# A gated cross-attention and LoRA block: a new order of work on five engines, and separate homes for weights that arrive late

### What is the reference?

```python
def block(x, ctx, mask, g_xattn, g_ffn, ...):
    # attention: 4 query heads of 128, one key/value head
    q = rope(einsum('BTD,NDH->BTNH', rmsnorm(layernorm(x)), q_w)) * 128 ** -0.5
    k, v = einsum('BSD,cKDH->cBSKH', rmsnorm(ctx), kv_w)      # k is roped as well
    probs = softmax(where(mask, q @ k, FILL))
    x = x + tanh(g_xattn) * einsum('BTNH,NHD->BTD', probs @ v, out_w)
    # experts: 8 of rank 16, the top 2 by the first row of each batch
    y = layernorm(x)
    gates = softmax(top2(y[:, 0] @ router_w))
    return x + tanh(g_ffn) * (y + (y @ lora_down * gates) @ lora_up)
```

### Which lines change?

The order of work changes on all engines, in the first chunk and in the loop over chunks. A new allocation `raw_late` lies over the buffers `eT` and is given back at once; the raw weights of key and value, down, up and the transposed output move there, while the output weights stay in `xb[2]`. All of them are issued early, in `load_late()`. The first query projection waits for its operands slice by slice. In the loop, the x part of down moves from the end of a chunk behind the first transposes of the next; the next chunk's first logits, the key transposes, the weighing of the last head and the up products change places. The semaphore `x_odd_done` becomes `x_first_done`: VectorE makes the low parts of slices 0 and 1, and GpSimd those of 2 and 3.

The diff, without the hunks for the `long()` path, renamed semaphores and minor moves on VectorE in the first chunk:

```diff
@@ -98,6 +98,9 @@
         k_sin = sb("k_sin", [P, KT, HD])
         probs = sb("probs", [P, 2, T, GK])
         pT = [sb(f"pT_{p}", [P, KT, CH], F32R) for p in "hl"]
+
+        with nc.sbuf_tensor("raw_late", [P, 2, HEADS, CH], F32) as raw_late:
+            pass
         eT = [sb(f"eT_{p}", [P, HEADS, CH], F32R) for p in "hl"]
         dT = [sb(f"dT_{p}", [P, CH], F32R) for p in "hl"]
         bias = sb("bias", [P, 2, GK])
@@ -136,9 +139,10 @@
 
         flat_probs = probs.rearrange("p a t n -> p (a t n)")
         raw_q = flat_probs.rearrange("p (f k n) -> p f k n", f=2, k=KC)
-        raw_kv = xb[2][:, 0:2, :].rearrange("p t n -> p (t n)").rearrange("p (k n) -> p k n", k=KC)
-        raw_dn = xb[2][:, 2, :].rearrange("p (k n) -> p k n", k=KC)
-        raw_up = xb[2][:, 3, :]
+        raw_kv = raw_late[:, 0, 2:4, :].rearrange("p t n -> p (t n)").rearrange("p (k n) -> p k n", k=KC)
+        raw_dn = raw_late[:, 1, 2, :].rearrange("p (k n) -> p k n", k=KC)
+        raw_up = raw_late[:, 1, 3, :]
+        raw_ot = [raw_late[:, k // 2, 4 + k % 2, :] for k in range(KC)]
         raw_o = xb[2][:, :, :]
 
         seen_row = tp[0][0:1, 0:B * NG].rearrange("o (b g) -> o b g", g=NG)
...
@@ -234,26 +238,23 @@
                 for c in range(N - RING, N):
                     sp.wait_ge(stored[c % RING], 32 * (c // RING) + (final if c == N - 1 else 32))
 
-            def load_late(step):
-                if step == 0:
-                    load(raw_dn, lora_down, "dn_in")
-                    load(raw_up, lora_up, "up_in")
-                if step == 1:
-                    sp.wait_ge(s["wkv_ok"], KC)
-                    sp.wait_ge(s["wd_ok"], 1)
-                    sp.wait_ge(s["wup_ok"], 1)
-                    load(raw_o, out_w, "wo_in")
-                if step == 2:
-                    sp.wait_ge(s["wo_ok"], NH)
-                    load(raw_o, out_w_t, "wot_in")
-
             load(mask_rows[:, :], mask.rearrange("b g k -> (b g) k"), "mask_in")
             load(rms[:, :], rms_scale, "rms_in")
             load(raw_q[:, 0], q_w[:, 0], "q_in0")
             load_dims(0)
             load(raw_kv, kv_w, "kv_in")
-            sp.dma_start(gates_in[:, 0:1], g_xattn.rearrange("(o n) -> o n", o=1).to_broadcast([P, 1])).then_inc(s["g_in"], 16)
-            sp.dma_start(gates_in[:, 1:2], g_ffn.rearrange("(o n) -> o n", o=1).to_broadcast([P, 1])).then_inc(s["g_in"], 16)
+
+            def load_late():
+                load(raw_dn, lora_down, "dn_in")
+                load(raw_up, lora_up, "up_in")
+                load(raw_q[:, 1], q_w[:, 1], "q_in1")
+                for j, g in enumerate((g_xattn, g_ffn)):
+                    load(gates_in[:, j:j + 1], g.rearrange("(o n) -> o n", o=1).to_broadcast([P, 1]), "g_in")
+                load(router32[:, :, :], router_w, "rt_in")
+                load(qtab[:, 1], q_table[:, 1], "tab_in1")
+                load(raw_o, out_w, "wo_in")
+                for half in (0, 1):
+                    load(raw_late[:, half, 4:6, :], out_w_t[:, 2 * half:2 * half + 2, :], "wot_in")
 
             def short():
                 def group_of_batch(b):
@@ -264,12 +265,9 @@
                 load_mask(0, group)
                 load(qtab[:, 0], q_table[:, 0], "tab_in0")
                 load_tokens(0)
-                load_late(0)
-                load(raw_q[:, 1], q_w[:, 1], "q_in1")
-                load(router32[:, :, :], router_w, "rt_in")
-                load(qtab[:, 1], q_table[:, 1], "tab_in1")
+                load_late()
                 sp.wait_ge(s["x_done"], 2)
-                sp.wait_ge(s["x_odd_done"], 2)
+                sp.wait_ge(s["x_first_done"], 2)
                 load_dims(1)
                 sp.wait_ge(s["c_done"], 2)
                 sp.wait_ge(s["ctx_stats"], 2)
@@ -283,18 +281,14 @@
                         sp.wait_ge(s["bias_ok"], b)
                         load_ctx(b, group, False)
                         load_mask(b, group)
-                        if c == 0:
-                            load_late(1)
                         sp.wait_ge(s["c_done"], 2 * b + 2)
                         sp.wait_ge(s["ctx_stats"], 2 * b + 2)
                         load_dims(c + 2)
-                        if c == 0:
-                            load_late(2)
                     elif c + 2 < N:
                         sp.wait_ge(s["x_done"], 4 * c + 6)
                         load_dims(c + 2)
                     if c == 0:
-                        sp.wait_ge(s["wod_full"], 1)
+                        sp.wait_ge(s["wo_ok"], NH)
...
@@ -468,18 +457,19 @@
                 x_low(1, 1, (0, 1))
                 normalize(1)
                 query(2)
-                x_low(1, 1, (2, 3))
+                x_low(1, 1, (2,))
                 query(3)
-                ln1_scale(1, 0)
-                ln1_scale(1, 1)
+                x_low(1, 1, (3,))
                 normalize(2)
                 query(4)
                 normalize(3)
+                ln1_scale(1, 0)
+                ln1_scale(1, 1)
+                query(5)
                 ctx_low(1, False)
                 ctx_scale(1)
-                query(5)
+                normalize(4)
                 query(6)
-                normalize(4)
                 query(7)
                 for c in range(1, N):
...
@@ -645,8 +639,9 @@
                 act.wait_ge(s["rt_neg"], b + 1)
                 act.activation(rt[:, 3, :], rt[:, 0, :], ACT.Exp, bias=rt[:, 2, 0:1]).then_inc(s["rt_exp"], 1)
 
-            x_high(0, 0, range(KC))
-            wq_high(0)
+            for k in range(KC):
+                x_high(0, 0, (k,))
+                wq_high(0, (k,))
 
             def short():
                 def exps(i):
...
@@ -683,38 +678,36 @@
                 tp_high(1)
                 q_high(2)
                 swap_halves(3)
+                down_up_high()
                 exps(2)
+                q_high(3)
                 e_high(1, "pv_full", 2)
-                q_high(3)
-                down_up_high()
                 swap_halves(4)
                 exps(3)
                 tp_high(2)
                 q_high(4)
                 swap_halves(5)
                 e_high(2, "pv_full", 3)
+                out_high()
+                exps(4)
                 tp_high(3)
+                q_high(5)
                 ctx_high(1, False)
-                exps(4)
-                q_high(5)
                 swap_halves(6)
                 v_high(1, v[1][0])
                 e_high(3, "pv_full", 4)
-                k_high(1, kT[1][0][:, :])
-                out_high()
                 q_high(6)
                 swap_halves(7)
+                k_high(1, kT[1][0][:, :])
                 out_down_high()
                 for c in range(1, N):
                     i, n, u = 4 * c, 4 * (c + 1), c // 2 + 1
                     last, odd = c == N - 1, c % 2 == 1
                     tp_high(i)
-                    if not last:
-                        x_high(c + 1, (c + 1) % 2, (0, 1))
                     q_high(i + 3)
+                    if not last:
+                        x_high(c + 1, (c + 1) % 2, range(KC))
                     exps(i + 1)
-                    if not last:
-                        x_high(c + 1, (c + 1) % 2, (2, 3))
                     e_high(i, "pv_full", i + 1)
                     if not odd:
                         d_high(c - 1)
@@ -730,31 +723,31 @@
                     tp_high(i + 2)
                     if not last:
                         q_high(n)
-                    exps(i + 3)
                     if odd:
                         y_high(c // 2)
+                    exps(i + 3)
                     if not last:
                         swap_halves(n + 1)
                     affine(c - 1, 0)
-                    affine(c - 1, 1)
-                    e_high(i + 2, "pv_full", i + 3)
                     if odd:
                         router_exp(c // 2)
-                    if keys_next(c):
-                        v_high(u, v[u % 2][0])
+                    e_high(i + 2, "pv_full", i + 3)
+                    affine(c - 1, 1)
 
                     tp_high(i + 3)
                     if odd:
                         d_high(c - 1)
                     if keys_next(c):
+                        v_high(u, v[u % 2][0])
+                    if not last:
+                        q_high(n + 1)
+                        exps(n)
+                    if keys_next(c):
                         k_high(u, kT[u % 2][0][:, :])
                     if not last:
-                        q_high(n + 1)
                         swap_halves(n + 2)
                     affine(c - 1, 2)
                     affine(c - 1, 3)
-                    if not last:
-                        exps(n)
                     e_high(i + 3, "pv_full", i + 4)
                     if not last:
                         q_high(n + 2)
...
@@ -1011,11 +1004,12 @@
             dve.tensor_scalar(rms1[:, :], rms[:, :], 1.0, None, ALU.add).then_inc(s["rms_ok"], 1)
             path_flags()
```

(176 more changed lines are left out.)

4 lines of the change are left out of this document (removed).

### Where does the old version spend its time?

The page is one execution under the profiler, slowest core; times in us unless marked ns, Lnnn a source line. Parts: engine busy times, 40 slices in busy tenths (PEclk is TensorE's granted clock), DMA queues, the critical chain, the costliest instruction groups (busy, mean ns, idle before and its releaser), DMA issues. The chain is left out here.

```text
span 487.3 us, 6670 instructions
## 1 busy us (share of the span) xinstructions
PE 424.0 (87%) x2113; PEld 354.5 (73%) x2113; DVE 305.3 (63%) x806; ACT 238.8 (49%) x569; POOL 250.0 (51%) x391
## 2 busy tenths in 40 slices
PE   3769797399979997999979997999989999978793
PEld 2658675388768886888768886887778888857582
DVE  3796774346576667756495759566485687571643
ACT  2456573254536456555556545536546466342202
POOL 3447676235536584675456566554557547122111
PEclk9797898599899998999999998999889999996897
DMA  7910322222004240222013320420012002000102
GB/s 242 401 74 1 111 87 86 87 87 86 1 1 153 73 140 8 87 87 88 0 44 129 112 87 1 173 83 4 1 76 98 1 1 87 1 1 1 72 15 93
DMA packets 11451, 36.32 MB, mean 75 GB/s; under 512 B 2320, under 2 KB 2320, under 8 KB 11152
## 3 DMA queue, kind: packets, MB, share of 16 engines
q1 hardware_dynamic: 11408, 35.81, 20.6%
HBM read 27.42 MB, written 8.39 MB: 73 GB/s over the span
## 5 line engine op out<-in xcount | busy, mean ns | idle before, releaser
L458 POOL TENSOR_SCALAR probs<-probs,lrec 128x256 f32<-128x256 f32 x128 | 61.5, 499 | 64.3 <-DVE lrec L1039 64.3
L656 ACT ACTIVATE probs<-probs,lmin 128x256 f32<-128x256 f32 x128 | 63.6, 498 | 48.1 <-DVE lmin L1033 48.0
L549 ACT ACTIVATE pT_h<-tp 128x512 fp32r<-128x512 f32 x64 | 34.7, 595 | 59.1 <-PE tp L1266 58.9
L1297 PE MATMUL qb<-xT_h,wq_h 128*128 128x512 f32 x120 | 51.7, 431 | 7.3 <-DVE wq_l L819 5.1
L819 DVE TENSOR_TENSOR pT_l<-tp,pT_h 128x512 fp32r<-128x512 f32 x64 | 41.1, 685 | 22.9 <-ACT pT_h L549 22.8
L1033 DVE CUSTOM_DVE_ANT_0 probs<-lg,bias,rs 128x256 f32<-128x256 f32 x128 | 54.3, 478 | 1.2 <-PE lg L1256 1.1
L356 POOL TENSOR_TENSOR xT_l<-xraw,xT_h 128x512 fp32r<-128x512 f32 x30 | 41.3, 1400 | 23.8 <-ACT xT_h L549 23.8
L405 POOL TENSOR_TENSOR q_swap<-q_swap,qtab 128x512 f32<-128x512 f32 x32 | 41.8, 1305 | 21.5 <-ACT q_swap L549 21.5
L1297 PE MATMUL qb<-xT_l,wq_h 128*128 128x512 f32 x120 | 50.1, 417 | 0.0
L1297 PE MATMUL qb<-xT_h,wq_l 128*128 128x512 f32 x120 | 49.9, 416 | 0.0
L549 ACT ACTIVATE q_swap<-qb 64x512 f32<-64x512 f32 x60 | 35.6, 593 | 24.9 <-PE qb L1297 23.8
(11 more groups left out here) (212 smaller groups left out, 1122.8 us busy)
## 6 DMA issues: line engine op xcount, KB each, us to landing
xraw<-in_x_dim_dram SPq DMA_DIRECT2D x16, 512.0 KB, 4.8
x<-in_x_tok_dram SPq DMA_DIRECT2D x16, 512.0 KB, 4.8
out_dram<-x SPq DMA_DIRECT2D x14, 512.0 KB, 2.6
xraw<-in_ctx_dim_dram SPq DMA_DIRECT2D x3, 512.0 KB, 3.7
xraw<-in_ctx_tok_dram SPq DMA_DIRECT2D x3, 512.0 KB, 4.5
probs<-in_q_w_dram SPq DMA_DIRECT2D x2, 512.0 KB, 7.9
ktab<-in_k_table_dram SPq DMA_DIRECT2D x4, 256.0 KB, 4.8
qtab<-in_q_table_dram SPq DMA_DIRECT2D x2, 512.0 KB, 9.7
```

The costliest lines, as they stand in the source:

```text
L458: pool.tensor_scalar(p, p, lrec[:, i % 2, qt:qt + 1], 1.0, ALU.mult, ALU.mult)\
L549: act.activation(dst, src, ACT.Copy, scale=scale).then_inc(s[done], 1)
L656: act.activation(p, p, ACT.Exp, bias=lmin[:, i % 2, qt:qt + 1], scale=-1.0, accum_out=lsum[:, i % 2, qt:qt + 1]).then_inc(s["ex_done"], 1)
L1297: last = pe.matmul(q_bank(n)[:, :], wq[p][:, k, h * HD:(h + 1) * HD], xT[home][q][:, k, :], start=(k == 0 and j == 0), stop=(k == KC - 1 a ...
```

### How long did it take before?

| | us |
|---|---|
| median of 3 runs | 489.62 (488.25 to 491.68) |
| the profiled execution | 489.04 |
| its span in the trace | 487.3 |
| TensorE (PE) busy | 424.0 (87%) |
| VectorE (DVE) busy | 305.3 (63%) |
| GpSimd (POOL) busy | 250.0 (51%) |
| ScalarE (ACT) busy | 238.8 (49%) |
| mean granted clock of TensorE | 0.928 (a share) |
| one exponential on ScalarE, 128x256, of 128 | 0.498 |

### Did it help?

The edit cost 3.8% of the run time.

The changed kernel takes 508.47 us (506.99 to 509.54, 4 runs) against 489.74 us before: ratio 1.0378, 95% interval 1.0329 to 1.0427. It is slower by 3.8%; the forecast was 466 us.

A forecast was written before the change was run, and what follows sets the result against it. TensorE was taken to set the pace, busy 424.0 of 487.3 us. Gains of 8 + 2 + 2 + 2 + 6 + 3 + 3 = 26 us, of which 24 were kept, gave 466 us, range 454 to 480.

The forecast's parts named there:

- The gain is the gaps that the new order closes: Whole kernel: TensorE, busy 424.0 of 487.3 us, sets the pace; closing its scattered idle gaps, plus returning clock, gives the gain.
- up, router and key turn: Steady chunks: TensorE's waits of 11.4, 6.7 and 5.5 us were to shrink, counted as gains of 6, 3 and 3 us.
- some would reappear at the earlier logits: Steady chunks: the reason for counting only 6, 3 and 3 us of the waits of 11.4, 6.7 and 5.5 us.
- the attention round trip becoming the limit: Loop: minima, exponentials, normalising, transposes slow by 1 us at each of 28 heads, costing 28 us; near 494 us; slower 0.03.
- the product of output and down weights: Before this product: the largest gap, 8.8 us, closes as transposed output weights arrive early in their own home; 8 us counted.
- the clock: Stretch 80 to 100 us: granted clock was 0.67, against 1.00 in the next; 2 us of gain counted.
- the first projection: Start-up: it waits 5.1 us for slices of x and weights; pipelined by slice, TensorE starts perhaps 2 us earlier.
- the second query's logits: Logits' longest wait, 4.6 us for that query's low part: centring of the next weights moves behind it on VectorE; 2 us.

### Why was the prediction wrong?

The main cause of the slowdown is one line of GpSimd's new order in the loop: the LayerNorm scales of the next chunk stand ahead of its second query, and must wait for VectorE's statistics. With that query alone put back ahead of them, the kernel took 492.71 us, 1.2% above the kernel before and not 3.8%; with another edit (the swap and the cosine moved forward) in both kernels, the same line was worth 2.0 points, 5.1% against 3.1%. The whole loss is in the loop's order: with the old loop behind the new first chunk, loads and homes the time was 485.55 us, ratio 0.9967 to before.

- "The gain is the gaps that the new order closes": this is the step that failed. The prediction took TensorE's old waits one by one and struck them out, and never followed the new order on GpSimd, ScalarE and VectorE to see what TensorE would wait for then. In the steady chunks it counted 12 us of gains for up, router and key turn; those three waits fell by 19.1 us (11.4 to 0, 6.7 to 1.6, 5.5 to 2.9), more than counted. What it allowed for new waits was that some would reappear at the earlier logits. But the query projections came to wait 24.4 us instead of 2.3, and the up products and the x part of down waited 10.0 us for the finals (VectorE's last step on each row tile of the chunk before) instead of 0.4: 31.7 us of new waits. The six steady chunks took 334.9 us instead of 312.0.
- How the line costs so much: in the stretch around 250 us GpSimd idled 4.39 us before the second scale and ended the query at 251.87 us. ScalarE waited 5.01 us for it, the minima and exponentials of the next chunk's first head came behind, the swap of the third query behind those, and TensorE stood still for 5.96 us before the fourth projection. It did so in the second, fourth and sixth chunk, and for 5.2 us in the seventh. Each engine works its list in the order in which it is written, so a query that needed no statistics waited for them (with its line put back it started at 238.62 us, ahead of the scales, and not at 249.21) and passed its delay on.
- What the other orders cost: with GpSimd's line put back 1.2% stayed. It is not the new place of the x part of down: putting that back too gave 501.87 us, about 8.5 us worse. It lies in the rest of the loop's order; the largest waits left were 11.9 us for the cosine and 11.0 us for the finals, but which item makes the loss is not shown, and no single edit took it out. The swap and the cosine moved ahead of exponentials and reciprocals alone gave 511.15 us, and on top of GpSimd's line 502.06; with two finals moved as well it was 506.94, and with GpSimd's line and the two finals alone 493.95. With the swap moved, the wait for the cosine shrank (24.4 to 14.3 us in the first of these) and that for the finals grew (10.0 to 20.8 us). What arrangement would bring the loop below the old one was not found.
- The strongest way to be slower was named as the attention round trip becoming the limit, 1 us a head and near 494 us. Its kind was partly right, since the chain runs through minima and exponentials; but the stalls of 5 to 6 us came once in four of the loop's seven chunks and not at each head, and they start in a query that waits for LayerNorm. It was given a chance of 0.03, though nothing in the profile had shown that the new order keeps the chains apart.
- The first chunk: 8 us for the product of output and down weights, 2 us for the clock, 2 and 2 us for the first projection and the second query's logits make 14 us; some 1.9 came (4.7 by the start of the second chunk, of which 2.9 are the x part of down moved behind it), 2.8 with the old loop behind it. The wait before the product did fall, but by 5.7 us (8.8 to 3.1), since the low part of the keys was not ready (the engines had not run dry in the old gap, as was assumed: VectorE and ScalarE were each busy 4.5 of its 8.8 us); that before the logits fell by 1.2 (4.6 to 3.4); and the first projection began at 13.03 instead of 15.67 us. But ScalarE now puts the split of the output weights (2.55 us) and the exponentials of a head (2.1 us) ahead of the context's high part, which began at 72.86 instead of 69.14 us, so the next batch's keys and values waited 5.8 us for the context's low part, a new wait. And the 2.6 us of the first projection were lost by 39 us, where the first transposes began at 39.0 against 38.5. With the old loop behind the new first chunk, loads and homes, all this was worth 0.3% and not 3%.
- The clock was counted as a gain of 2 us around the product of output and down weights. The product itself took 6.69 us and not 5.46, at a mean granted clock of 0.55 (89.70 to 96.40 us) against 0.69 (92.90 to 98.50 before); it took 5.20 us with GpSimd's line put back and 5.29 with the old loop, so this loss is not a steady one, but no gain showed either. In the loop the clock came out as a small loss. The rows of work before the stall and of the stalled projection, both of 128x512 matmuls in the main (length, then busy of PE, PEld, DVE, ACT, POOL, then the granted clock, DMA share and GB/s):

```profile
246.00:249.00 3.00, 3.00 (x15) 2.24 (x14) 3.00 (x8) 0.90 (x2) 0.64 (x2) 1.00 0.00 0
257.90:263.00 5.10, 5.10 (x12) 4.04 (x13) 2.23 (x4) 2.42 (x4) 4.10 (x6) 0.50 0.09 37
```

After 5.96 us of idleness TensorE ran at 0.50 of full speed, its lower level of 1.2 GHz, and 12 matmuls took 5.37 us where they take 2.94 at full clock: the four stalls of over 5 us cost 2.2 to 2.5 us each beyond themselves. Over the six chunks the busy time grew by 3.4 us only, in part because the kernel before had such stretches too: its projections behind the 2.8 us waits for the key turn took 4.14 and 4.59 us. The Trainium skill, "TensorE: Matmul & The Clock Gate", section "What's actually happening", says that the throttled state is the default and that activity releases the throttle. The trace agrees in part: the granted clock was 0.50 over those 12 matmuls and 1.00 behind them (263.30 to 266.30 us), but at the start it was already 1.00 (6.50 to 10.30 us), where TensorE had done a single matmul of 16x16.

### What carries over to other kernels?

When fixed instruction lists are reordered on several engines at once, do not strike out the old waits one by one: take one repeated stage, write down for each engine when each item can start in the new order, and look for the item that now stands behind a late input it does not need. Check the helper engines' lists too, even when the engine is idle half of the time: GpSimd was busy 48% of the span and one line there cost some 12 us (508.47 us with it, 2.5 points less without). A wait that moves when it is cured belongs to a chain (the swap moved forward took 10.1 us off one wait and put 10.8 us on another), so judge an edit by the sum of the waits in the stage and the time, never by its own line.

The Trainium skill, "Perfetto Trace Analysis", section "Optimization Strategy", says that the same gap repeating on the engine that should be saturated can mean that SBUF or PSUM has no room for the next tile, as with too few buffers. Here a gap of 5.95 us came back every second chunk, and one query put back ahead of two scales on GpSimd, with the same buffers, cut it to 3.3 us; such a gap can be one of order.

### What did the runs show that was not expected?

What a stall cost in clock was not settled by its length alone. Query projections at full clock took 2.93 to 3.06 us. With GpSimd's line put back and the swap and the cosine moved, the projections behind stalls of 1.07 us took 3.02 to 3.04 us. In the changed kernel those behind 5.95 us took 5.10 to 5.46 us. Of those behind 3.3 us in the kernel with GpSimd's line put back two took 5.46 and one 3.02 us: the same stall cost 2.4 us more or nothing.

A cure may cost more than the wait it removes: the swap and the cosine moved forward took 10.1 us off one wait and raised the time from 1.0378 to 1.0506 of the kernel before. And a move that looks harmless may matter: with GpSimd's line put back, the x part of down behind the next chunk's first transposes saved about 8.5 us against its old place at the end of the chunk.
